# Second cross attention: the last key's values are summed on GpSimd, and the output product comes a step later

### What does this kernel compute?

```python
q = (x @ Wq.T).reshape(b, t, h, s)
k_ = (context @ Wk.T).reshape(b, tc, h, s)
v = (context @ Wv.T).reshape(b, tc, h, s)
dot = jnp.einsum('bthd,bchd->bhtc', q * inv4, k_ * inv4)
attn = jax.nn.softmax(dot, axis=-1)
out = jnp.einsum('bhtc,bchd->bthd', attn, v).reshape(b, t, e)
return out @ Wo.T + bo
...
x = x + _L1_xattn_ref(_layernorm(x, axis=-1), ctx_1024, ...)
```

### What does the change do?

GpSimd adds `end_v` to the sum of the heads, so that one product with Wo is left of two. That product goes from step b = 2 to the end of step b = 3. The addition of its result into X, and the row statistics of X behind it, go from step b = 3 to step b = 0 of the next tile (`at(5)`), and TensorE's wait for that addition goes with them. The normalization of the next tile (`z`) stays in step b = 0 and goes from before the maxima to behind the weighted values. TensorE and VectorE run five stages deep and no longer four.

```diff
--- before.py
+++ after.py
@@ -1432,7 +1432,7 @@
     s = {n: m.sem("p6_" + n) for n in (
         "z", "zT_ps", "zT", "q_ps", "q", "kv_ps", "kv", "k_end", "scores", "most_a", "most_b", "exp_b", "pT_ps",
         "pT_a", "pT_b", "recip", "spread_share", "spread", "o_ps", "share", "masked", "end_v",
-        "halves", "oT", "y_ps", "xb", "weighted")}
+        "halves", "heads", "oT", "y_ps", "xb", "weighted")}
     ctx_in = [m.sem("p6_ctx_in_a"), m.sem("p6_ctx_in_b")]
     experts_in = m.sem("p6_experts_in")
     y_in = [m.sem("p6_y_in_a"), m.sem("p6_y_in_b")]
@@ -1535,10 +1535,10 @@
 
                 if b == 1 and at(2).live:
                     pe.wait_ge(s["zT"], at(2).nth())
+                if b == 0 and at(5).live:
+                    pe.wait_ge(tail.x_new, at(5).nth())
                 if b == 2 and at(2).live:
                     pe.wait_ge(s["q"], at(2).nth())
-                if b == 3 and at(4).live:
-                    pe.wait_ge(tail.x_new, at(4).nth())
 
             def before_shares(at, b):
 
@@ -1588,11 +1588,10 @@
                         nc.tensor.transpose(misc_ps, z[:, nxt.par, :], ident).then_inc(s["zT_ps"], 1)
                     if b == 1 and nxt.live:
                         mm(misc_ps, m.w["WqT_x"][:, :], zT[:, nxt.par, :], start=True, stop=True).then_inc(s["q_ps"], 1)
-                    if b == 2 and prev.live:
+                    if b == 3 and prev.live:
                         pe.wait_ge(s["oT"], prev.nth())
-                        mm(misc_ps, oT[:, prev.par, :], m.w["WoT_x"][:, :], start=True, stop=False)
-                        mm(misc_ps, end_v[:, prev.par, :], m.w["WoT_x"][:, :], start=False, stop=True).then_inc(s["y_ps"], 1)
-            over_tiles(pe, 4, steps)
+                        mm(misc_ps, oT[:, prev.par, :], m.w["WoT_x"][:, :], start=True, stop=True).then_inc(s["y_ps"], 1)
+            over_tiles(pe, 5, steps)
 
         @block.scalar
         def _(act):
@@ -1654,7 +1653,7 @@
                                             negate=True).then_inc(s[most], 1)
 
             def steps(at):
-                cur, nxt, prev = at(3), at(2), at(4)
+                cur, nxt, prev, gone = at(3), at(2), at(4), at(5)
                 for b in range(B4):
                     t, u = near(at, b, -1)
                     if t.live:
@@ -1662,11 +1661,11 @@
                         if past(t, u, 2):
                             dve.wait_ge(s["spread_share"], seq(t, u, 2))
                         nc.vector.reciprocal(recip[:, u % 2, :], total[:, u % 2, :]).then_inc(s["recip"], 1)
-                    if b == 0 and nxt.live:
-                        dve.wait_ge(joined.pool_step, nxt.nth(joined.steps))
-                        if nxt.past(2):
-                            dve.wait_ge(s["zT_ps"], nxt.before(2))
-                        normed(m, z[:, nxt.par, :], nxt, m.RZ).then_inc(s["z"], 1)
+                    if b == 0 and gone.live:
+                        dve.wait_ge(s["y_ps"], gone.nth())
+                        dve.wait_ge(s["xb"], gone.nth())
+                        nc.vector.tensor_tensor(m.X[:, gone.cols()], misc_ps, xb[:, gone.par, :],
+                                                ALU.add).then_inc(tail.x_new, 1)
                     if b == 1 and nxt.live:
                         dve.wait_ge(s["zT_ps"], nxt.nth())
                         if nxt.past(2):
@@ -1681,17 +1680,17 @@
                             misc_ps.rearrange("p (b i) -> p b i", i=LEN).unsqueeze(2).broadcast_to([P, B4, H4, LEN]),
                             heads.unsqueeze(1).unsqueeze(3).broadcast_to([P, B4, H4, LEN]),
                             ALU.mult).then_inc(s["q"], 1)
-                    if b == 3 and prev.live:
-                        dve.wait_ge(s["y_ps"], prev.nth())
-                        dve.wait_ge(s["xb"], prev.nth())
-                        nc.vector.tensor_tensor(m.X[:, prev.cols()], misc_ps, xb[:, prev.par, :],
-                                                ALU.add).then_inc(tail.x_new, 1)
                     if cur.live:
                         largest(cur, b)
                     t, u = near(at, b, -2)
                     if t.live:
                         take_share(t, u)
                         finish(t, u)
+                    if b == 0 and nxt.live:
+                        dve.wait_ge(joined.pool_step, nxt.nth(joined.steps))
+                        if nxt.past(2):
+                            dve.wait_ge(s["zT_ps"], nxt.before(2))
+                        normed(m, z[:, nxt.par, :], nxt, m.RZ).then_inc(s["z"], 1)
                     if b == 1 and prev.live:
                         if prev.past(2):
                             dve.wait_ge(s["y_ps"], prev.before(2))
@@ -1707,9 +1706,9 @@
                         nc.vector.tensor_copy(pT[:, u % 2, 2:4], turned_ps[1]).then_inc(s["pT_b"], 1)
                     if b == 1 and at(1).live:
                         joined.dve(dve, at(1))
-                    if b == 3 and prev.live:
-                        tail.dve(dve, prev)
-            over_tiles(dve, 4, steps)
+                    if b == 0 and gone.live:
+                        tail.dve(dve, gone)
+            over_tiles(dve, 5, steps)
 
         @block.gpsimd
         def _(pool):
@@ -1744,7 +1743,11 @@
                         pool.wait_ge(s["halves"], prev.nth())
                         if prev.past(2):
                             pool.wait_ge(s["y_ps"], prev.before(2))
-                        nc.gpsimd.tensor_tensor(oT[:, prev.par, :], halves[:, 0, :], halves[:, 1, :], ALU.add).then_inc(s["oT"], 1)
+                        nc.gpsimd.tensor_tensor(oT[:, prev.par, :], halves[:, 0, :], halves[:, 1, :], ALU.add).then_inc(s["heads"], 1)
+                        pool.wait_ge(s["heads"], prev.nth())
+                        pool.wait_ge(s["end_v"], prev.nth())
+                        nc.gpsimd.tensor_tensor(oT[:, prev.par, :], oT[:, prev.par, :], end_v[:, prev.par, :],
+                                                ALU.add).then_inc(s["oT"], 1)
                     t = at(1)
                     if b == 0 and t.live:
                         pool.wait_ge(y_in[t.par], t.nth_of_pair(16))
```

### What did one profiled run look like?

How to read it: one execution, slowest core, us unless ns; L and a number is a source line. 1 busy time by engine, 2 the same in 40 slices (tenths; PEclk the granted TensorE clock), 3 DMA queues, 4 the chain that set the end, 5 groups by cost and what they waited for, 6 DMA issues and landing times. The chain is left out here.

```text
span 1491.8 us, 49249 instructions
## 1 busy us (share of the span) xinstructions
PE 1248.6 (84%) x15586; PEld 1084.6 (73%) x15587; DVE 1006.2 (67%) x3247; ACT 836.9 (56%) x2658; POOL 830.2 (56%) x1700
## 2 busy tenths in 40 slices
PE   3998698887489994999999999999969987369990
PEld 2777688776479993777777777777758877269990
DVE  4774378886446662788888788888759998523334
ACT  1664376664234442777777777777737776135550
POOL 2674035676646663566665666656434577736660
PEclk9997589997589996999999999999979999579995
DMA  7994651221122212322111111111000000122215
GB/s 236 328 361 145 228 157 53 69 69 44 57 64 64 66 54 65 97 65 81 35 38 50 35 53 35 41 47 32 16 16 3 17 29 27 59 56 71 67 59 176
DMA packets 93088, 121.84 MB, mean 82 GB/s; under 512 B 12402, under 2 KB 66931, under 8 KB 92947
## 3 DMA queue, kind: packets, MB, share of 16 engines
q1 hardware_dynamic: 74258, 82.70, 18.2%
q0 software_dynamic: 13312, 34.69, 6.5%
q10 hardware_dynamic: 5376, 2.63, 0.6%
HBM read 89.48 MB, written 30.49 MB: 80 GB/s over the span
## 5 line engine op out<-in xcount | busy, mean ns | idle before, releaser
L1611 ACT ACTIVATE p_prob<-six,p_nm 128x257 f32<-128x257 f32 x512 | 235.9, 474 | 121.5 <-DVE p_nm L1653 120.6
L1653 DVE TENSOR_REDUCE p_nm<-six 128x2 f32<-128x514 f32 x256 | 164.9, 685 | 36.4 <-PE six L1509 34.8
L1863 PE MATMUL bank<-sb_w,m_experts_aT 128*128 x1152 | 155.3, 278 | 2.7 <-ACT m_experts_aT L1892 2.2
L1842 POOL DMA_INDIRECT expert_outputs<-m_experts_y,m_experts_dest x144 | 142.3, 988 | 26.1 <-POOL m_experts_tiny L1841 15.8
L1879 PE MATMUL six<-m_experts_xT,m_experts_w 128*128 128x128 f32 x1152 | 156.0, 279 | 0.0
L791 POOL DMA_INDIRECT expert_inputs<-p_r_x,p_r_slot x128 | 126.2, 986 | 36.5 <-issue 35.6
L1863 PEld LDWEIGHTS bank<-sb_w,m_experts_aT 128*128 128x128 f32 x1152 | 141.3, 193 | 5.8 <-issue 5.6
L1879 PEld LDWEIGHTS six<-m_experts_xT,m_experts_w 128*128 128x128 f32 x1152 | 143.4, 196 | 0.5
L1530 PE MATMUL six<-sb_const,p_prob 128*128 128x128 f32 x1024 | 140.7, 281 | 0.0
L1390 POOL TENSOR_TENSOR p_score<-p_score,p_mx 128x512 f32<-128x512 f32 x64 | 67.1, 1049 | 124.6 <-DVE p_mx L1335 123.1
L1733 POOL TENSOR_TENSOR p_spread<-p_recip,sb_const 128x128 f32<-128x128 f32 x128 | 51.2, 400 | 150.2 <-DVE p_recip L1664 150.1
(11 more groups left out here) (293 smaller groups left out, 3504.5 us busy)
## 6 DMA issues: line engine op xcount, KB each, us to landing
ctxT_ring<-ctxT SPq DMA_DIRECT2D x32, 512.0 KB
ctxN_ring<-ctxN POOLq DMA_DIRECT2D x32, 512.0 KB, 5.5
p_ctxT<-ctxT SPq DMA_DIRECT2D x32, 512.0 KB, 3.6
m_experts_x<-expert_inputs SPq DMA_DIRECT2D x144, 64.5 KB
bd_scores<-p_rows SPq DMA_DIRECT2D x32, 256.0 KB, 2.9
p_bd<-bd_scores SPq DMA_DIRECT2D x32, 256.0 KB
sb_w<-w SPq DMA_DIRECT2D x32, 256.0 KB
p_y<-expert_outputs SPq DMA_DIRECT2D x32, 128.0 KB, 3.3
```

The source lines that it names most:

```text
L1611: last = nc.scalar.activation(prob[:, b, g, :], scores_ps[:, g, 0:CTX], ACT.Exp, bias=nm[:, b % 2, g:g + 1], accum_out=total[:, b % 2, g:g ...
L1653: nc.vector.tensor_reduce(nm[:, b % 2, g:g + 2], scores_ps[:, g:g + 2, 0:CTX], AX.X, ALU.max, negate=True).then_inc(s[most], 1)
L1842: nc.gpsimd.indirect_dma_start(m.ys_dram[:, :], bass.IndirectOffsetOnAxis(ap=dest[:, t.par:t.par + 1], axis=0), y[:, t.par, :], None).then ...
L1863: last = nc.tensor.matmul(ps[6 + t.two][:, 0:D], aT[:, t.two, f * P:(f + 1) * P], m.w2[:, DS(held[p] + f * D, D)], start=(f == 0), stop=(f ...
```

### How fast was the old version?

| | us |
|---|---|
| median of three runs | 1492.5 (1491.97 to 1501.98) |
| the profiled execution's own time | 1493.61 |
| span of its trace | 1491.8 |
| stretch of the 32 tiles' weighing with values (L1562) | 598.4 to 1086.0 |
| in 640 to 1040, busy share of TensorE / VectorE / ScalarE / GpSimd | 96 / 81 / 75 / 61 % |
| granted clock of TensorE in that stretch | 1.00 |

### What was predicted before the run?

A loop of scores, maxima, exponentials and next scores was taken to set the pace, except in step b = 2, where TensorE came late. Per tile -0.52 + 0.05 + 0.15 = -0.32 us, -10 us; extra stage about 1 us; 1484 us, range 1476 to 1493.

### What happened to the run time?

The changed kernel took 1479.69 us (median of four runs, 1475.88 to 1480.93) against 1492.24 us before (median of four; the 1492.5 above is of three of them). The ratio, worked out from all these runs, is 0.99, with a 95% interval from 0.9871 to 0.9928: 11 to 19 us less. The profiled execution took 1475.88 us.

The account below looks back on a forecast made before the run.

Parts of the forecast that it names:

- step b = 2: Next scores start 0.67 us after the last exponential, behind two output products; removing both saves at most 0.52 us per tile, 16.6 us.
- the 1% that was held likeliest: Whole kernel: a time within 1% of before, chance 0.79; faster by over 1% had 0.14, slower by over 1% 0.07.
- GpSimd's addition: GpSimd's extra addition is off the path, since that engine waits much of the time; no cost was given.
- the one that is left there: Output product moved into step b = 3: fills 0.23 us of TensorE's idle time and adds about 0.05 us.
- The mis-sized term: Step b = 1: reciprocal and zT come later, so the weighing comes an estimated 0.15 us later per tile.
- The extra stage: The fifth pipeline stage of TensorE and VectorE costs about 1 us at the end.
- The way to a slower kernel: VectorE late in step b = 0 delays step b = 1's maxima; 0.8 us lost per tile gives +0.33 us, 1503 us.

### Why was the prediction right, and where its sizes were off?

The prediction was 1484 us with 1476 to 1493; measured was 1479.7. The direction, the mechanism and the range held. The gain is 0.84% by the medians and 1.0% by the ratio, at the edge of the 1% that was held likeliest. One term was left out and one was put too low; they have opposite signs and cancel in part, and that is luck.

The pass goes through 32 tiles in steps b = 0 to 3, and in each step TensorE's scores wait for ScalarE's last exponential of the step before. The main cause of the gain is that step b = 2, the only step in which TensorE came clearly later than that, was freed of both output products. The step fell from 4.245 to 3.682 us, 0.563 us per tile, and 16.6 us over the pass. The wait of the next scores behind the last exponential fell from 0.665 to 0.147 us, 0.518 us, where the prediction, from one tile, had put 0.52 and 16.6 us.

It took both halves of the change. With GpSimd's addition alone and the one product left in step b = 2, that step fell by 0.226 us, and the kernel took 1488.7 us against 1496.0, ratio 0.9939. With both products moved to step b = 3 and none saved, step b = 2 was free, but step b = 3 took 3.902 us and not 3.677, and the kernel took 1486.33 us, ratio 0.9944. Step b = 3 has room for one product and not for two. The prediction gave the one that is left there 0.05 us; it costs nothing that can be measured (3.673 us before, 3.677 after).

GpSimd's addition was held to be off the path, and is: in the tile that was read it ended 3.4 us before the product that reads it.

The term that the prediction left out is what z, the normalization of the next tile, gives back by leaving its place ahead of the maxima in step b = 0. The prediction named z only among the things that delay step b = 1. Moving z alone, in the kernel before, took 0.146 us off step b = 0 and cost step b = 1 nothing. With the whole change step b = 0 lost 0.186 us, 4.5 us over the pass, nearly all of it in twelve tiles. It was missed by the choice of tile. The code runs two tiles in a round of its loop, and the two are not alike: before, step b = 0 took 3.72 us in one and 4.08 us in the next, all through the loop. The prediction read the first. In the second VectorE was idle for 0.46 us before the reciprocal, then made z, and the maxima began 1.29 us after the scores and not 0.86.

The mis-sized term is what step b = 1 loses: 0.15 us was predicted, 0.280 us was measured, and 7.0 us over the pass where 0.15 us in 32 tiles would be 4.8. Its mechanism is as the prediction gave it. VectorE makes zT, its copy of the transposed z, later, and TensorE's weighing of the values waits for that: the wait grew by 0.27 us per tile. It too differs between the two tiles. The weight loads ahead of the weighing waited 0.50 us in one and 0.74 in the next, against 0.33 before. The step itself took 3.84 and 4.10 us against 3.68, so the estimate of 0.15 was right for the kind of tile that was read. The prediction named z and the row statistics of X as what delays zT. With the statistics moved on to step b = 3, z where the change puts it, step b = 1 was back at 3.677 us; so z alone costs it nothing, and whether the statistics alone would cost as much no run shows. The kernel was no faster for that (1480.31 us, 0.9908 of before), since the statistics then delayed the addition into X and the weighing of step b = 0, which rose to 3.962 us.

Both terms belong to the loop. In the tiles that the code writes out ahead of it and behind it, z and the statistics have the same new places, and step b = 1 took 3.68 us before and after; step b = 0 took 3.65 to 3.67 us there before and had next to nothing to give. The statistics are therefore not enough by themselves to make zT late: inside the loop the same operations of VectorE stand further apart, 0.44 us between the starts of the two parts of the statistics and 0.33 outside it.

The sum is -0.563 - 0.186 + 0.280 + 0.004 = -0.465 us per tile, where the prediction had -0.32; over the pass it is 13.9 us less, where the prediction had 10. Another 1.3 us of the traced pass's 15.1 are the granted clock in its first tile. The extra stage was put at 1 us. From the last scores of the pass to the end of the program, the three traced kernels with five stages took 413.5 to 414.2 us, and the three with four took 410.1 to 412.5 us: 1 to 4 us, of the size of the scatter.

The way to a slower kernel, VectorE so late that the maxima of step b = 1 come 0.8 us later, did not come. Even in the worse tile they began 0.92 us after the scores and not 0.77, 0.15 us late; the other 0.27 us of that tile's longer step is TensorE, whose next scores came later than the exponentials by 0.52 us and not the usual 0.15 to 0.25.

### What carries over to other kernels?

Where several engines turn in a loop of fixed steps, measure for every step how long after its last result the next one starts. Work taken out of the one step that shows more than the bare hand-over is worth that excess, work moved into a step with idle time is free up to that time, and the engine's total busy share tells neither. Where code is unrolled by two, read both tiles: here the sizes of steps b = 0 and b = 1 were right for the tile that was read and wrong for its neighbour. Tiles that the code writes out outside its loop are an experiment that costs nothing: the same work in the same order, without the loop.

### What did the runs show of the hardware?

The turn of the loop over pairs of tiles has a price on VectorE. In every second tile of the kernel before, its reciprocal at the start of step b = 0 came after 0.46 us of idle time that the profile puts down to issue (5.5 us in 12 times), although the exponentials and its own last operation were done, and 0.23 us more were idle ahead of z. The traces show that it is the turn: these are the twelve places of the pass where the loop goes from one round to the next, and the same place in the tiles written out ahead of the loop and behind it has no such idle time. In the changed kernel with the statistics in step b = 3 the loop has one round less, and there it is 0.43 to 0.46 us in 11 places. It costs nothing where VectorE would wait anyhow, as in the changed kernel, where that reciprocal waits for the exponentials.

z took 0.35 us where a GpSimd operation overlapped it by about 0.2 us or less, and more where one overlapped most of it. In the run of the change with the statistics moved to step b = 3 it took 0.50 us beside a GpSimd addition from 782.95 to 783.41, and 0.35 us in the tiles between, where the overlap with GpSimd is 0.18 us. With z alone moved, one overlapped it by 0.45 us, and it took 0.54. In the kernel before it took 0.41 to 0.45 us under an overlap of 0.33 to 0.38, and its mean fell from 0.43 to 0.35 us with the change, a small gain that came with the move. The Trainium skill, in "SBUF — State Buffer", section "Who interferes with whom", says that VectorE shares one pair of SBUF ports with GpSimd and that `tensor_scalar`, where it runs in a mode with two ports, is fully blocked by a GpSimd operation that came first. The traces here agree that z is longer beside GpSimd, but show no full block: z, begun 0.04 us after that addition, was 0.15 us longer, not the 0.42 us for which the addition went on. Whether z ran in such a mode no row shows.

The passes ahead of this one scatter, and the scatter goes with TensorE's granted clock. This pass's first scores came at 584.2 to 592.1 us in the six traces, behind code that is the same in all: at 584.2 to 588.6 in the four whose granted clock up to there was 0.86, at 591.6 and 592.1 in the two where it was 0.85. That is half of the gain. A change of 4 us in this pass is lost in the medians of ten runs, but shows in the steps of its trace, and in the times when runs of the same mean granted clock are compared.
